# Second context and tables inside the experts stage; self attention's normalising on VectorE, the embedded norm's rows on ScalarE

### What is the reference?

```python
# x: (8, 256, 256), ctx: (8, 64, 256); 16 heads of 128, 4 key/value heads, all float32
h = x + tanh(g_xattn[0]) * cross_attention_0(norm(x), ctx)
# layer 0: norm, causal self attention, norm, mixture of experts
n = norm(h);  a = n + self_attention(norm(n))           # rope, softmax, wo
m = norm(a);  p = softmax(m @ w_gate);  top 2 of 4 experts
moe = sum_e comb[:, e] * (gelu(m @ we1[e] + be1[e]) @ we2[e] + be2[e])
h = h + tanh(g_ffn[0]) * (a + moe)
# layer 1: queries see the context's 64 keys and, causally, the 256 own keys
q, k = rope(rms(n @ wq)), rope(rms(n @ wk));  v = n @ wv
kc, vc = rms(ctx @ wk_ctx), ctx @ wv_ctx                # "the second context"
h = h + tanh(g_xattn[1]) * (softmax([q kc, causal(q k)] / sqrt(128)) @ [vc, v] @ wo)
h = h + tanh(g_ffn[1]) * gated_ffn(norm(h))             # silu, ternary weights
```

### Which lines change?

The second context's stage is gone: its loads, matmuls, norms and evictions are spread over the experts' loop, and so are the last attention's tables, which GpSimd now multiplies there. Squares of the context's keys are summed by ScalarE, in place of GpSimd and VectorE. `pO` serves the context, so the experts' embedded norm has `pF` alone and its eviction comes one batch later. The preparation of the experts' bias moves from the start of the kernel into the experts. In self attention ScalarE writes the exponentials back into the PSUM bank of the scores, VectorE normalises them from there into `PB`; the embedded norm's rows are made by ScalarE as scale and bias, for which GpSimd makes the negated product of mean and inverse root (`shift`), and its turns are placed elsewhere.

```diff
 row_norm:
+            def shift(e, b):
+                e.wait_ge(s_rs, b + 1)
+                x = nmr[:, b, :]
+                e.tensor_tensor(x, mv[:, 0, b, :, 0], rstd[:, 0, b, :], ALU.mult).then_inc(s_m, 1)
+                e.wait_ge(s_m, b + 1)
+                e.tensor_scalar(x, x, -1.0, None, ALU.mult).then_inc(s_sh, 1)
+            def rows_act(e, b):
+                e.wait_ge(s_sh, b + 1)
+                for t in range(T):
+                    ins = e.activation(xn[:, b % 2, t, :], R[:, T * b + t, :], ACT.Identity,
+                                       scale=rstd[:, 0, b, t:t + 1], bias=nmr[:, b, t:t + 1])
+                ins.then_inc(s_xn, 1)
 self_attention, pe, scores(i, h):
-                    e.wait_ge(q["sct"], pos(HG * i + h - 1))
+                    e.wait_ge(q["pn"], pos(HG * i + h - 1))
 self_attention, pe, loop:
                     if one:
                         proj(j, 3)
+                    if i >= 27:
+                        norm_tr(i - 27)
                     attend(i, 0)
-                    if i >= 27:
-                        logits(i - 27)
...
-                    if i >= 26:
-                        norm_tr(i - 26)
+                    if i >= 27:
+                        logits(i - 27)
                     p_tr(i, 3)
 self_attention, act, exp(i, h):
                         x = PB[:, h, OFF[t]:OFF[t] + WID[t]]
-                        ins = e.activation(x, x, ACT.Exp, scale=-1.0, bias=nm[:, h, t:t + 1],
+                        y = pS[:, h % 2, OFF[t]:OFF[t] + WID[t]]
+                        ins = e.activation(y, x, ACT.Exp, scale=-1.0, bias=nm[:, h, t:t + 1],
                                            accum_out=sm[:, h, t:t + 1])
-                def normalise(i, h):
-                    e.wait_ge(q["rs"], HG * i + h + 1)
-                    for t in range(T):
-                        x = PB[:, h, OFF[t]:OFF[t] + WID[t]]
-                        ins = e.activation(x, x, ACT.Copy, scale=rs[:, h, t:t + 1])
-                    ins.then_inc(q["pn"], 1)
 self_attention, dve:
+                def normalise(i, h):
+                    e.wait_ge(q["rs"], HG * i + h + 1)
+                    for t in range(T):
+                        x = slice(OFF[t], OFF[t] + WID[t])
+                        ins = e.tensor_scalar(PB[:, h, x], pS[:, h % 2, x], rs[:, h, t:t + 1], None, ALU.mult)
+                    ins.then_inc(q["pn"], 1)
...
                     soft(i, 2)
-                    if i >= 27:
-                        norm_low(i - 27)
                     w_high(i)
+                    o_low(i, 0)
                     recip(i, 2)
-                    o_low(i, 0)
+                    normalise(i, 2)
                     soft(i, 3)
 experts, pe:
+                def context_k(x):
+                    e.wait_ge(q["ctx"], 64)
+                    e.wait_ge(q["ckb"], x)
+                    for k in range(KD):
+                        ins = e.matmul(pO[:, :], cT[:, k, x * P:(x + 1) * P], wkv[:, 0, k, :],
+                                       start=(k == 0), stop=(k == KD - 1))
+                    ins.then_inc(q["ck"], 1)
+                def context_t(x):
+                    e.wait_ge(q["ckn"], x + 1)
+                    e.wait_ge(q["cte"], x)
+                    for h in range(NKV):
+                        ins = e.transpose(pO[:, h * P:(h + 1) * P], kb[:, x, h * P:(h + 1) * P], ident[:, :])
+                    ins.then_inc(q["ct"], 1)
+                def context_v(x):          # as context_k, with wkv[:, 1], after the keys' transposes
...
                     down(c)
+                    if 2 <= c < 6:
+                        context_k(c - 2)
+                    if 8 <= c < 12:
+                        context_t(c - 8)
+                    if 13 <= c < 21 and c % 2:
+                        context_v((c - 13) // 2)
 experts, act:
+                    if 6 <= c < 10:
+                        context_squares(c - 6)
+                    if 12 <= c < 16:
+                        context_t_ev(c - 12)
+                    if 17 <= c < 25 and c % 2:
+                        context_v_ev((c - 17) // 2)
-                    if c % E == 2 and c > E:
-                        norm_high(c // E - 1)
+                    if c % E == 2 and c > 2 * E:
+                        norm_high(c // E - 2)
 experts, dve:
+                    if 3 <= c < 7:
+                        context_copy(c - 3)
+                    if 7 <= c < 11:
+                        context_norm(c - 7)
 experts, pool:
+                for j, (o, a, w) in enumerate(((cosk, cosT, 2), (sink, sinT, 3), (cosT, cosT, 0),
+                                               (sinT, sinT, 1))):
+                    e.tensor_tensor(o[:, :, :], a[:, :, :], bc(wrow[:, w, :], 1, T), ALU.mult
+                                    ).then_inc(q["table"], 1)
...
+                    if i == 1:
+                        for x in range(4):
+                            context_inverse(x)
 cross_attention_1, act:
+                e.activation(unused[:, :], mhalf[:, 0:1], ACT.Exp)
                 take_kv(0)
 cross_attention_1, dve: the four table multiplications and their wait are gone
```

More of the change, by code:

```diff
@@ L43 @@
 Phase = namedtuple("Phase", "sync gpsimd scalar vector tensor")
-RowNorm = namedtuple("RowNorm", "stats inverse rows turn")
+RowNorm = namedtuple("RowNorm", "stats inverse rows turn shift rows_act")
 def ds(i, n=1):
@@ L161, in build @@
         before = sb("before", [P, E, E])
-        until_experts = ExitStack()
-        b2s = sb("b2s", [2, E * D], F32R, until_experts)
-        ones = sb("ones", [2, P], F32R, until_experts)
         def init_sp(sp):
@@ L349, in row_norm @@
         def row_norm(name, scope, xn=None):
-            s_bs, s_st, s_p, s_rs, s_xn = (sem(f"{name}_{x}") for x in ("bst", "stats", "pool", "rstd", "xn"))
+            s_bs, s_st, s_p, s_rs, s_xn, s_m, s_sh = (
+                sem(f"{name}_{x}") for x in ("bst", "stats", "pool", "rstd", "xn", "mean", "shift"))
+            nmr = sb(name + "_nmr", [P, B, T], F32, scope)
             bst = sb(name + "_bst", [P, 2, T, 6], F32, scope)
@@ L384, in turn @@
                 return ins
-            return RowNorm(stats, inverse, rows, turn)
+            def shift(e, b):
[10 more added lines that the diff above has]
+                ins.then_inc(s_xn, 1)
+            return RowNorm(stats, inverse, rows, turn, shift, rows_act)
         def columns(b):
@@ L534, in cross_attention_0 @@
             mask = sb("x0_mask", [P, T, SC], F32, x0)
[L535 to L539, removed]
+            s_c, s_w, s_m = (sem(f"x0_{x}") for x in ("c", "wq", "moe"))
             def pre_sp(e):
@@ L547, in pre_sp @@
                 e.dma_start(be1[:, :], d["be1"]).then_inc(s_m, 16)
-                e.dma_start(b2[:, :], d["be2"].partition_broadcast(2)).then_inc(s_m, 16)
                 e.dma_start(before[:, :, :].rearrange("p e n -> p (e n)"),
                             d["earlier"].partition_broadcast(P)).then_inc(s_m, 16)
[L552 to L556, removed]
             def pre_dve(e):
                 e.wait_ge(s_c, 80)
+                e.wait_ge(s_m, 32)
                 e.tensor_tensor(wcol[:, 2:3], wcol[:, 0:1], wcol[:, 1:2], ALU.mult).then_inc(s_w, 1)
-                e.wait_ge(s_b2h, 1)
-                e.scalar_tensor_tensor(b2s[:, :], b2h[:, :].bitcast(F32), row[:, 0:1], b2[:, :],
-                                       ALU.mult, ALU.add)
             def pre_act(e):
[L566 to L569, removed]
+                e.wait_ge(s_m, 32)
                 e.wait_ge(s_w, 1)
@@ L854, in cross_attention_0 @@
             close_phase(name)
-            return Phase(pre_sp, pre_pool, pre_act, pre_dve, None), first, norm, Phase(sp, pool, act, dve, pe)
+            return Phase(pre_sp, None, pre_act, pre_dve, None), first, norm, Phase(sp, pool, act, dve, pe)
         pre0, context0, n0, cross0 = cross_attention_0()
@@ L902, in self_attention @@
             for i in range(NI):
-                turns += [("p", i, 0)] + [("gate", i - 27)] * (i >= 27) + [("p", i, 1), ("p", i, 2)]
-                turns += [("norm", i - 26)] * (i >= 26) + [("p", i, 3)]
-            turns += [("gate", 5), ("norm", 6), ("gate", 6), ("norm", 7), ("gate", 7)]
+                late = [i - 27] * (i >= 27)
+                turns += [("p", i, 0)] + [("norm", b) for b in late] + [("p", i, 1), ("p", i, 2)]
+                turns += [("gate", b) for b in late] + [("p", i, 3)]
+            turns += [(x, b) for b in (5, 6, 7) for x in ("norm", "gate")]
             place = {x: c for c, x in enumerate(turns)}
@@ L1059, in pe @@
                     attend(i, 3)
+                norm_tr(5)
                 out_proj(NI - 1, 0)
@@ L1111, in o_ev, with norm_rows @@
                     e.activation(OTh[:, i % 2, h, :], pO[:, 0:S], ACT.Copy).then_inc(q["oth"], 1)
+                def norm_rows(b):
+                    if b >= 2:
+                        e.wait_ge(q["tr"], place["norm", b - 2] + 1)
+                    else:
```

(184 more changed lines are left out.)

### What does the profiler show before the change?

The page is one execution under the profiler, slowest core; times in us unless marked ns, Lnnn a source line. Parts: engine busy times, 40 slices in busy tenths (PEclk is TensorE's granted clock), DMA queues, the critical chain, the costliest instruction groups (busy, mean ns, idle before and its releaser), DMA issues.

```text
span 1977.5 us, 36578 instructions
## 1 busy us (share of the span) xinstructions
PE 1766.0 (89%) x11648; PEld 1584.3 (80%) x11648; DVE 1102.2 (56%) x3117; ACT 1307.1 (66%) x4205; POOL 1069.7 (54%) x1187
## 2 busy tenths in 40 slices
PE   3599999359999999999979975899999999999798
PEld 1388888249999999999868762788888888888798
DVE  1477777646666666667755541455555555565322
ACT  1277777258888878887743322688888888888321
POOL 2433334389989888988821102544444454455364
PEclk9699999679999999999989987899999999999899
DMA  3000001110000000000000001000000000000000
GB/s 109 22 17 17 17 23 33 45 32 17 17 23 13 17 23 17 17 13 17 12 9 27 27 9 55 4 11 11 8 11 11 8 11 14 13 19 13 4 22 22
DMA packets 28384, 40.23 MB, mean 20 GB/s; under 512 B 4770, under 2 KB 18338, under 8 KB 27940
## 3 DMA queue, kind: packets, MB, share of 16 engines
q1 hardware_dynamic: 28196, 37.90, 6.5%
HBM read 33.69 MB, written 4.19 MB: 19 GB/s over the span
## 4 chain that ended last, share of the span: by engine, by line
PE 61%; ACT 15%; issue 7%; DVE 6%; POOL 4%; DMA 1%; POOLq 0%; SPq 0%; ACTq 0%; DVEq 0%
PE pS L965 3%; ACT pA L1584 3%; PE pF L511 3%; PE pF L513 3%; PE pF L512 3%; PE pA L513 3%; PE pA L511 3%; PE pA L512 3%; PE pF L698 3%; PE pS L677 3%; PE pA L956 3%; PE pA L957 3%; PE pA L958 3%; PE pO L984 2%; ACT x_P L1610 2%
## 5 line engine op out<-in xcount | busy, mean ns | idle before, releaser
L511 PE MATMUL pA<-Wh,XTh 128*128 128x512 f32 (+1 forms) x512 | 223.2, 436 | 6.6 <-DVE x_tk L1720 3.6
L1323 POOL TENSOR_TENSOR f_sw<-f_sw,f_sin 128x512 f32<-128x512 f32 x128 | 179.7, 1404 | 49.5 <-ACT f_sw L1076 49.5
L513 PE MATMUL pA<-Wh,XTl 128*128 128x512 f32 (+1 forms) x512 | 190.0, 371 | 0.0
L512 PE MATMUL pA<-Wl,XTh 128*128 128x512 f32 (+1 forms) x512 | 189.1, 369 | 0.0
L1076 ACT ACTIVATE f_sw<-pA 64x512 f32<-64x512 f32 x256 | 151.8, 593 | 33.4 <-PE pA L958 29.4
L1326 POOL TENSOR_TENSOR f_sw<-f_sw,f_RB 128x512 f32<-128x512 f32 x128 | 167.6, 1309 | 10.0
L956 PE MATMUL pA<-XTh,Wh 128*128 128x256 f32 x512 | 162.7, 318 | 10.9 <-DMA wg<-in_w_gate 10.0
L1610 ACT ACTIVATE x_P<-x_P,x_nm 128x192 f32<-128x192 f32 (+1 forms) x256 | 127.8, 504 | 34.4 <-DVE x_nm L1732 34.4
L506 POOL TENSOR_TENSOR Wl<-RAW,Wh 128x256 fp32r<-128x256 f32 (+3 forms) x64 | 60.8, 951 | 161.8 <-ACT Wh L499 161.8
L957 PE MATMUL pA<-XTl,Wh 128*128 128x256 f32 x512 | 144.9, 283 | 0.0
L958 PE MATMUL pA<-XTh,Wl 128*128 128x256 f32 x512 | 144.8, 283 | 0.0
(11 more groups left out here) (269 smaller groups left out, 6110.8 us busy)
## 6 DMA issues: line engine op xcount, KB each, us to landing
RAW<-in_w_f SPq DMA_DIRECT2D x32, 256.0 KB, 2.6
RAW<-in_w_x SPq DMA_DIRECT2D x32, 160.0 KB, 2.2
RAW<-in_w_x SPq DMA_DIRECT2D x32, 128.0 KB, 2.0
RAW<-in_w_ff SPq DMA_DIRECT2D x8, 288.0 KB, 2.7
R<-in_x SPq DMA_DIRECT2D x4, 512.0 KB, 5.7
x_spill<-R SPq DMA_DIRECT2D x1, 2048.0 KB, 7.5
RAW<-in_w_moe SPq DMA_DIRECT2D x8, 256.0 KB, 2.6
moe_xs<-x_spill SPq DMA_DIRECT2D x8, 256.0 KB, 3.0
```

What stands on the lines that cost most here:

```text
L511: e.matmul(o, ah, bh, start=first, stop=False)
L512: e.matmul(o, ah, bl, start=False, stop=False)
L513: return e.matmul(o, al, bh, start=False, stop=last)
L1323: e.tensor_tensor(y, y, bc(sind[:, :], 1, 2), ALU.mult).then_inc(q["swm"], 1)
```

### What were the times without the change?

| what | before |
|---|---|
| median of 3 runs | 1979.54 us |
| profiled execution: time; span in the trace | 1979.25; 1977.5 us |
| TensorE (PE) busy | 1766.0 us, 89% |
| VectorE (DVE) busy | 1102.2 us, 56% |
| ScalarE (ACT) busy | 1307.1 us, 66% |
| GpSimd (POOL) busy | 1069.7 us, 54% |
| L1105, ScalarE normalises self attention's probabilities | 256 times 447 ns, 101.4 us |
| L1210, VectorE masks and copies scores out of PSUM | 256 times 352 ns (custom operation) |
| PE busy, 900 to 1005 us; 1005 to 1040 us | 95.95 us; 26.02 us |
| PE busy, 1186 to 1240 us | 28.92 of 54 us |

### What was predicted before the run?

TensorE was taken to bound the stages, latency the stretch between experts and last attention. Removed stretch, context's work in the experts and self attention's last iterations: 1979.5 - 41 + 19 - 7 = 1950.5; predicted 1950 us, range 1938 to 1965.

### What happened to the run time?

Run time went down by 2.8%.

After the change the kernel takes 1923.22 us (median of 4 runs, 1920.61 to 1924.18), beside 1978.72 us before in the same comparison: a ratio of 0.9722, 95% interval 0.9704 to 0.974.

The account below looks back on a forecast made before the run.

Parts of the forecast that it names:

- the removed stretch: Between experts and last attention: 48.3 us of loads, second context and tables go, saving 41 us.
- The step that failed: In the experts: the context's matmuls and transposes add 17 us, plus 2 for waits around the single shared bank.
- which has no room: In the experts: TensorE, busy 110.67 of 126 us, cannot absorb the context's matmuls, so they cost time.
- the shared bank: In the experts: waits around the single shared bank add 2 us.
- The context's price: In the experts: sixteen matmuls and sixteen transposes cost at most 19.4 us at the old rates, taken as 17.
- the estimated 7: Start of the last attention: first key/value projection, squares and inverse norm, formerly covered, take about 7 us.
- Self attention: 7 us forecast: Self attention's last iterations: 7 us given back, after about 2 us of added steps in the tail.
- The steady part kept its pace as forecast: Self attention's steady part: TensorE's queue waits no longer for a score bank than already for normalised rows.
- 2.8 were estimated: Self attention: VectorE's normalising adds 2.8 us an iteration of 18, which its idle time holds.
- The strongest way to end slower: Self attention's steady part: VectorE, blocked by each exponential, holds TensorE up, costing 42 us, about 1992 us; slower 0.05.
- The forecast gain: Self attention's last iterations: of TensorE's 11.3 us of waits for ScalarE's evictions, 7 are given back.
- The wait for the last norm's rows: Self attention's tail: added steps for the norm's shift on GpSimd cost about 2 us.

### Why was the prediction right in direction and wrong in size?

**What the measured gain is made of.** The main cause of the 55.5 us is the removed stretch between the experts and the last attention: 48.3 us of loads, second context and tables shrank to 5.1. It counts in full because the second cause pays for the context's new place: the embedded norm's eviction, one batch later in ScalarE's queue, took 16 us out of the experts (1959.78 beside 1975.84 us with that edit alone), and the context's matmuls and transposes put 15.5 back. Self attention's part gives about 7 us more (1968.84 beside 1975.84 us alone; 7.5 by the ratio). With the 4.4 us of the last attention, told below, that makes about 55 us: 43.2 + 16 - 15.5 + 7 + 4.4.

**The step that failed: the experts were said to grow by 19 us.** It was argued that the context's matmuls move to the experts' TensorE "which has no room", 17 us plus 2 for the shared bank. The stage did not grow: 146.8 us before, 146.7 after. The price was near the truth (15.5 on the chain, and 12.6 to 16 by the run without that work; none of TensorE's waits in the stage is for the shared bank), but the sum held only this half. The diff also moved `norm_high`, ScalarE's eviction of the embedded norm's turned rows, from the batch it belongs to into the next, and that line was not priced. The trace of the kernel before had shown it: ScalarE waited 91.1 us in total at those evictions for transposes that TensorE had not yet made; TensorE was busy 110.67 of 126 us (1060 to 1186), and of the 15.3 us left over 4.7 were the wait for the last norm's rows and the rest its idling for late Gelus. "No room" was the wrong reading of that window. TensorE's waits for late Gelus, 11.7 us over the whole stage, are less than the 16 that the edit gave. Most of the rest is in TensorE's busy time: with the late eviction alone it fell from 128.93 to 124.28 us for the same matmuls, while the mean granted clock rose from 0.93 to 0.99. Whether the idling was what lowered the clock was not tried apart. The freed 16 us less the context's 15.5 leave the experts where they were.

**Why an engine that was idle most of the time could do this.** In the experts of the kernel before, ScalarE worked 36.73 of 126 us. But its queue is served in order: in the batch at 1142 us it stood 11.39 us at the eviction with the next Gelus ready behind it, and TensorE, whose first products run three chunks ahead, ran out of work. The Trainium skill, PSUM — Partial Sum Buffer, section Engine vs sequencer instructions, says that the queues of ScalarE, VectorE and GpSimd are strictly first in, first out; the trace agrees, since none of the Gelus behind the eviction started before it.

**The context's price was right by two errors.** Four records (instructions as the trace lists them) of the second context took 3.73 us before, and sixteen matmuls were charged at that rate. The trace has two records for each of those float32 matmuls, so the rate was for two matmuls, not four, and the work is 32 records. But they ran at a granted clock of 0.52 (1196 to 1200 us), about the lower of TensorE's two levels, after it had idled 9 us for the load: 0.93 us each. Inside the busy experts, at a granted clock of 1.00, the upper level (1044 to 1047 us), four take 1.72, 0.43 each. Twice the number at half the price: 14.9 us were charged for the matmuls, 13.8 measured. For the transposes 4.5 were charged and 1.8 measured, as four took 1.13 us before and take 0.44 in the busy experts.

**The removed stretch: 41 us forecast, 43.2 measured.** The mechanism, that loads and tables moved under the experts no longer stand alone, was right. What the stretch had covered (first projection, squares, inverse norm) now takes 5.1 us, not the estimated 7.

**Self attention: 7 us forecast, 7.0 (medians) to 7.5 (ratio) measured with that part alone.** The steady part kept its pace as forecast, with VectorE at 366.01 of 484 us in place of 295.96; some 2.6 us more an iteration, where 2.8 were estimated. The strongest way to end slower, that VectorE's in-order wait for each exponential would hold TensorE up, did not come: VectorE had waited for the exponentials before too, at the reciprocals, 45.4 us between 416 and 900 us, and waits 34.6 there now. The forecast gain was in the last iterations: TensorE's waits ahead of the attention products fell from 11.3 to 5.7 us, those for ScalarE's evictions to 2.4. The wait for the last norm's rows, for which 2 us were added, went from 3.4 to 4.3. From the twenty-fifth output added to the first Gelu TensorE's busy time fell as well, from 125.5 to 121.6 us, at a granted clock of 0.96 in place of 0.94; for that the forecast had no term.

**What stays open.** From the first rotation of the last attention to the end the profiled execution is 5.8 us shorter, for which the forecast had nothing. About 4.4 lie inside the last attention: from first rotation to last scores 593.6 us before and 589.2 after, 593.7 with the late eviction alone and 592.1 with self attention's part alone (both leave the context a stage of its own), 587.7 with the context left out. They lie in TensorE's busy time, 576.2 us before and 571.3 after for the same matmuls. The granted clock of the first 63 us was 0.89 before and 0.97 after; before, it stood at 0.72 between 1186 and 1240 us, where TensorE was busy 28.92 of 54 us. That the removed stretch is what had lowered the clock is not shown: with the late eviction alone, which keeps the stretch, the first 63 us had 0.95 and the whole was no shorter.

### What carries over to other kernels?

When work is moved into a stage, price every line of the diff that touches that stage's queues, also those that only make room; here one moved eviction was worth as much as all the work moved in. An engine with 70% idle time can still be the brake: look at its longest waits, ask which instructions stand ready behind them, and put an instruction that needs another engine's late result where that result is already there. What TensorE's busy share lacks to 100% in a stage that it limits can be idling that another engine causes, as here, and its granted clock says whether the busy part is at its best.

### What did the runs show of the hardware that was not expected?

With GpSimd filling `x_VC` with zeros (3.59 us), a VectorE TENSOR_SCALAR of 128x16 that takes 0.18 us otherwise took 2.28, to the end of the fill, while a TENSOR_TENSOR with two inputs took its usual 0.23 during it. The Trainium skill, SBUF — State Buffer, section Who interferes with whom, says that `tensor_scalar` can enter a mode that needs the pair of ports shared with GpSimd and then blocks fully, and that an instruction with two inputs contends only with a GpSimd instruction that reads; the trace agrees on both.
